# One load for film's weights, identity and columns; the sum of the keys ahead of a root; the mean square ahead of a burst's last heads

## The chip, the cores and the metric

The kernel runs on one Trainium2 chip, on all 8 of its cores, which share nothing: each core has 4 of the 32 batch elements. The metric is the device time in microseconds of the slowest core. Engines are named TensorE (PE, its weight loads PEld), VectorE (DVE), ScalarE (ACT), GpSimd (POOL) and SyncE (SP, which issues most of the DMAs here).

## The reference

It is one block of a conditioned transformer, with 128 tokens of 128 features in each batch element, 16 heads of 8 features, in float32.

```python
x = rmsnorm(tokens, attn_norm_w)
scale, shift = split(modulation @ film_w.T + film_b, 2)
x = x * (1.0 + 0.1 * tanh(scale))[:, None, :] + shift[:, None, :]
q, k, v = split(x @ qkv_w.T + qkv_b, 3)
q, k = apply_rope(q), apply_rope(k)
tokens = tokens + attention(q, k, v, valid keys) @ out_w.T + out_b
query = rmsnorm(tokens, sq_norm_w); src = rmsnorm(seq_tokens, s_norm_w)
attended = cross attention(query, src) @ mha_out_w.T + mha_out_b
update = attended * valid_rows
tokens = tokens + sigmoid([tokens, update] @ gate_w.T + gate_b) * update
h = rmsnorm(tokens, ffn_norm_w); g, val = split(h @ gu_w.T + gu_b, 2)
return tokens + (silu(g) * val) @ down_w.T + down_b
```

## The kernel before

Each engine has its own list of instructions, written out by hand, and semaphores tie the lists together. Nothing reorders them.

**The head of the kernel.** SyncE issues the loads in this order: the first half of x (two of the four batch elements), film's two weight blocks (part of `we`), the identity `eye`; then, when x has landed, the four query and key weights (`we`) and the rotary tables `turns`; then, when film's weights have landed, the second half of x and the value weights; then, behind `we` and `turns`, the rest. ScalarE issues two loads of its own ahead of all its work: the columns `col` (28 per partition: biases, norm weights, the modulation, and the columns that pick heads) and the mask, one row of 512 bytes read for each of the 128 partitions. The two queues run on the same DMA engines.

The first half of x is squared on ScalarE (line 664), which also makes the mean (line 741); GpSimd raises it to the power -1/2 (`root`, line 545), having built `pick` from a column first (line 617); VectorE multiplies x by it (`x_n`, `norm_x`, line 935); TensorE transposes the product with the identity (`turn`, line 247); ScalarE applies film on the way out of PSUM (`xm`, line 671); and TensorE makes rotated queries and keys of it (`rotated`, line 256). Film itself is two small products on TensorE (line 240), a tanh on ScalarE (line 750) and three small operations on VectorE (lines 941 to 946), which stand behind `x_n` in VectorE's list. TensorE's list begins with 8 matmuls on zeros (`warm_up`, line 232); 3 more stand behind the first transpose and 2 behind the first rotated products.

VectorE multiplies the rotated products by cosines and sines (`rope`, line 848), and the pairs are added on VectorE for the queries of batch element 0 and on GpSimd otherwise (`add_turned`, line 579). In GpSimd's list the keys' sum of batch element 0 stands behind the root of the second half of x.

**The bursts.** Attention, self and cross, is 8 units (a kind and a batch element), and TensorE's work on them is 17 bursts. A burst runs the first scores of one half unit (lines 301, 319) and the second, shifted scores of an earlier one (lines 311, 325) head by head, four heads each. Between bursts stand the transpose of the maxima (line 334), the weighting of the values (line 349) and dense products. In odd bursts from the fifth on TensorE also makes the mean square of a batch element's tokens (line 370), from squares that ScalarE makes (line 712), between the second and the third head; GpSimd takes the root (line 541), TensorE transposes it (line 376) into bank ("r2", n), VectorE makes the norm from it (line 892), and TensorE makes the cross query of it (`dense`, line 267) into the other of the two banks that `take` hands out in turn.

```python
if h == 2 and squares_of is not None:
    pe.wait_ge(sq2_set, squares_of + 1)
    mean_square(("ss2", squares_of), sq2[:, of(squares_of)])
```

Of the kernel before, what the change touches and what calls it, by code (L numbers as in the profile page):

```python
# [44 lines left out]

W_FILM, W_Q, W_QS, W_K, W_KS, W_V, N_EARLY = 0, 2, 3, 4, 5, 6, 7
W_OUT, W_CQ, W_CK, W_CV, N_MID = 0, 1, 2, 3, 4
# [6 lines left out]
N_C = C_CVB + 1  # L54
WARM_0, WARM_1, WARM_2 = 8, 3, 2
I_EYE, I_COS, I_SIN = 0, 1, 2

# [9 lines left out]

def build(nc, x_tok, x_feat, side_tok, mask, tables, cols, w_early, w_mid, w_late, gu_rows, out):
    with ExitStack() as ctx:
# [6 lines left out]
        def bank(name):  # L76
# [6 lines left out]
        mask_u8 = sb("mask_u8", [128, T], U8)  # L83
        eye = sb("eye", [128, 128])
        turns = sb("turns", [D, 2, S])
        col = sb("col", [D, N_C])
        we, wm, wl = sb("we", [D, N_EARLY, D]), sb("wm", [D, N_MID, D]), sb("wl", [D, N_LATE, D])
# [46 lines left out]
        x_in_s = [sem(f"x{p}_loaded") for p in range(PAIRS)]  # L134
        s_in_s, x_t_s, mask_s, eye_s, turns_s, col_s, wf_s, we_s, wv_s, wm_s, wl_s, gu_s = (sem(n) for n in (
            "side_loaded", "x_feat_loaded", "mask_loaded", "eye_loaded", "turns_loaded", "cols_loaded", "film_loaded",
            "early_loaded", "values_loaded", "mid_loaded", "late_loaded", "gu_rows_loaded"))
# [74 lines left out]
        def _(pe):  # L212
# [21 lines left out]
            def film():  # L234

                pe.wait_ge(wf_s, 16)
                pe.wait_ge(col_s, 16)
                to, done = take("film", 2)
                for n in range(2):
                    mm = pe.matmul(to[:, n * NB:(n + 1) * NB], we[:, W_FILM + n, :], col[:, C_COND:C_COND + NB],  # L240
                                   start=True, stop=True)
                mm.then_inc(done, 1)
# [26 lines left out]
            def burst(k, squares_of=None):  # L269
# [43 lines left out]
                for h in range(HT):  # L313
                    if h == 2 and squares_of is not None:
                        pe.wait_ge(sq2_set, squares_of + 1)
                        mean_square(("ss2", squares_of), sq2[:, of(squares_of)])
                    for n, j in a:
                        (ph, b), rows = divmod(n, NB), tile(j)
                        mm = pe.matmul(bank_of_a(n, j)[:, of(h)], by_head[ph][rows, b, h, :], keys[ph][rows, of(b)],  # L319
                                       start=False, stop=h == HT - 1)  # L320
                        if h == HT - 1:
                            mm.then_inc(a_done, 1)
                    for n, j in e:
                        (ph, b), rows = divmod(n, NB), tile(j)
# [93 lines left out]
            film()  # L418
            pe.wait_ge(eye_s, 16)
            pe.wait_ge(x_normed, 1)  # L420
            turn(("xm", 0), x_n, 0, PB, PB)
            warm_up(WARM_1)
            rotated(0, G2)
            rotated(1, G0)
            warm_up(WARM_2)
            for k in range(BURSTS - 5):
# [3 lines left out]
                if not even:  # L430
                    if k == 1:
                        pe.wait_ge(eye_set, 1)
                    turn_tops(half)
                    if k == 1:
                        rotated(3)
                    if n >= -1:
                        weigh(n + 1, 0)
                    if 0 <= n < NB:
                        turn_root(("r2", n), 2, n)
                    if n >= -1:  # L440
                        weigh(n + 1, 1)
                    if 0 <= n < NB:
                        taken(pe, ("r2", n))
                        dense(("cq", n), wm[:, W_CQ, :], norm2[:, of(n)])
                    if k == 3:
                        pe.wait_ge(s_normed, 1)
                        turn("side", s_n, 0, NB, 1)
                    continue
# [64 lines left out]
        def _(sp):  # L513
            sp.dma_start(x_in[:, 0:PB, :], x_tok[:, 0:PB, :]).then_inc(x_in_s[0], 16)
            sp.dma_start(we[:, W_FILM:W_Q, :], w_early[:, W_FILM:W_Q, :]).then_inc(wf_s, 16)
            sp.dma_start(eye[:, :], tables[:, I_EYE, :]).then_inc(eye_s, 16)
            sp.wait_ge(x_in_s[0], 16)
            sp.dma_start(we[:, W_Q:W_V, :], w_early[:, W_Q:W_V, :]).then_inc(we_s, 16)
            sp.dma_start(turns[:, :, :], tables[:, I_COS:I_SIN + 1, :]).then_inc(turns_s, 16)
            sp.wait_ge(wf_s, 16)  # L520
            sp.dma_start(x_in[:, PB:, :], x_tok[:, PB:, :]).then_inc(x_in_s[1], 16)
# [16 lines left out]
        def _(pool):  # L538
# [76 lines left out]
            pool.memset(v_pad[SELF][:, :, :], 0.0).then_inc(pads_set, 1)  # L615
            pool.wait_ge(col_s, 16)
            pool.tensor_copy(pick[:, :], col[:, C_PICK:C_PICK + 1].to_broadcast([128, 128])).then_inc(pick_set, 1)
# [6 lines left out]
            for ph in range(2):  # L624
                heads = v_pad[ph][:, :, :].rearrange("t b (n c) -> t (b n) c", c=52)
                pool.memset(heads[:, :, 16:17], 1.0).then_inc(pads_set, 1)
                pool.memset(heads[:, :, 35:36], 1.0).then_inc(pads_set, 1)
            pool.wait_ge(pads_set, 5)
            pool.wait_ge(mean_set[0], PAIRS)
            root(0, slice(PB, NB))  # L630
            pool.wait_ge(root_set[0], PAIRS)
            add_turned(0, (1,))
            add_turned(1)
# [25 lines left out]
        def _(act):  # L659
            act.dma_start(col[:, :], cols).then_inc(col_s, 16)  # L660
            act.dma_start(mask_u8[:, :], mask.to_broadcast([128, T])).then_inc(mask_s, 16)

# [75 lines left out]
            def mean_of_x(p):  # L738
# [3 lines left out]
                               ).then_inc(mean_set[0], 1)  # L742

            act.wait_ge(x_in_s[0], 16)
            for b in range(PB):
# [92 lines left out]
        def _(dve):  # L838
# [103 lines left out]
            dve.wait_ge(film_set, 1)  # L942
            dve.wait_ge(col_s, 16)
            dve.tensor_scalar(film_mul[:, :], film_th[:, :], col[:, C_ANW:C_ANW + 1], None, ALU.mult
# [77 lines left out]
def position_tables():  # L1022


    freqs = np.exp(np.arange(0, HD, 2, dtype=np.float32) * np.float32(-math.log(10000.0) / HD))
    angles = np.arange(S, dtype=np.float32)[None, :] * freqs[:, None]
    sign = np.tile(np.array([-1.0, 1.0], np.float32), HD // 2)[:, None]
    cos_rows = np.repeat(np.cos(angles), 2, axis=0)
    sin_rows = np.repeat(np.sin(angles), 2, axis=0) * sign
    return np.ascontiguousarray(np.stack(  # L1030
        [np.eye(128, dtype=np.float32), np.tile(cos_rows, (H, 1)), np.tile(sin_rows, (H, 1))], axis=1),
        np.float32)
# [63 lines left out]
```

## Time and profile before

| | us |
|---|---|
| median of the runs (2 runs, 88.33 to 88.45) | 88.39 |
| the profiled execution | 88.27 |
| its span, first to last instruction, core 5 | 86.4 |
| span of the fastest core, core 0 | 84.6 |
| TensorE busy, of that span | 77.2 |
| VectorE, ScalarE, GpSimd busy | 52.5, 45.3, 28.7 |

The rows are of core 5, the slowest, where they name no other. The device time holds some 1.9 us that the span doesn't. Rows of instructions give the start and the duration in us, the engine, the line and operation, what is written from what, the count, and in brackets how long the engine was idle before it and what ended that. SPq and ACTq are the issues of DMAs by SyncE and ScalarE. PEld is the weight load of TensorE. Ends of matmuls are modelled.

### The profile page before, as it was taken

The page shows a single profiled execution, that of the slowest core. Times are in us where ns is not written, and L with a number is a line of the kernel's source. Part 1 is how long each engine was busy: PE and PEld are TensorE (multiplying, and loading weights), DVE is VectorE, ACT ScalarE, POOL GpSimd, SP SyncE. Part 2 cuts the span into 40 slices and gives each one's busy share as a digit, 9 for nine tenths or more (in the row PEclk, how much of TensorE's full clock was granted, in tenths as well). Part 3 has the DMA queues.
Part 4 walks back from the last instruction along what each step waited for, and adds up shares of the span by engine and source line. Part 5 has one row for each costly group of instructions (what it writes and reads, how often), then busy time and mean ns, then how long its engine had stood idle before and what let it go on. Part 6 is the DMA issues. An engine that isn't in the chain of part 4 may idle for free.

```text
span 86.4 us, 2711 instructions; the slowest of 8 cores (84.6 to 86.4 us)
## 1 busy us (share of the span) xinstructions
PE 77.2 (89%) x1111; PEld 59.5 (69%) x1111; DVE 52.5 (61%) x132; ACT 45.3 (52%) x116; POOL 28.7 (33%) x63
## 2 busy tenths in 40 slices
PE   3926999799989999999999999798899999999970
PEld 1306596588958658868667567666786779889950
DVE  4510659899567478577777676677701677648340
ACT  2801638657798773772572572873628825521200
POOL 7840052756900225525524624604201300340000
PEclk9999999999999999999999999999999999999999
DMA  0786798800000000000000000000000000100111
GB/s 10 117 57 201 130 296 185 299 4 8 4 8 0 4 8 0 0 8 0 0 0 8 0 4 8 0 0 8 0 0 0 8 0 0 30 0 8 30 30 30
DMA packets 2484, 3.24 MB, mean 37 GB/s; under 512 B 412, under 2 KB 1820, under 8 KB 2472
## 3 DMA queue, kind: packets, MB, share of 16 engines
q1 hardware_dynamic: 2184, 2.99, 13.2%
q10 hardware_dynamic: 288, 0.08, 2.4%
q8 instruction: 9, 0.15, 0.6%
q14 instruction: 3, 0.02, 0.1%
HBM read 2.80 MB, written 0.26 MB: 35 GB/s over the span
## 4 chain that ended last, share of the span: by engine, by line
PE 67%; ACT 12%; DMA 7%; issue 5%; DVE 5%; SPq 0%; DVEq 0%
PE ps_a L319 10%; ACT probs L697 8%; DMA we<-w_early 7%; PE ps_o L349 7%; PE ps_b L325 5%; PE ps_g L256 5%; PE ps_g L399 4%; PE ps_g L319 4%; PE ps_g L267 4%; PE ps_a L301 3%; PE ps_g L413 3%; PE ps_b L399 2%; PE ps_g L262 2%; PE ps_b L311 2%; PE ps_g L247 2%
## 5 line engine op out<-in xcount | busy, mean ns | idle before, releaser
L697 ACT ACTIVATE probs<-ps_b 128x512 f32<-128x512 f32 x30 | 16.7, 594 | 12.3 <-PE ps_b L325 12.3
L325 PE MATMUL ps_b<-by_head,keys 32*128 32x128 f32 x240 | 17.7, 274 | 0.0
L862 DVE TENSOR_REDUCE top<-ps_a 128x4 f32<-128x512 f32 x21 | 13.9, 683 | 5.8 <-PE ps_a L319 3.2
L319 PE MATMUL ps_a<-keys,by_head 32*128 32x128 f32 x168 | 17.0, 275 | 0.0
L325 PEld LDWEIGHTS ps_b<-by_head,keys 32*128 32x128 f32 x240 | 16.2, 186 | 0.0
L319 PEld LDWEIGHTS ps_a<-keys,by_head 32*128 32x128 f32 x168 | 15.7, 186 | 0.2
L349 PE MATMUL ps_o<-probs,v_pad 128*32 128x128 f32 x256 | 10.3, 279 | 0.7 <-ACT probs L697 0.2
L541 POOL TENSOR_TENSOR rt<-ms,minus_half 128x1 f32<-128x1 f32 x8 | 4.4, 552 | 18.4 <-ACT ms L708 18.4
L319 PE MATMUL ps_g<-keys,by_head 32*128 32x128 f32 x72 | 10.1, 274 | 0.0
L319 PEld LDWEIGHTS ps_g<-keys,by_head 32*128 32x128 f32 x72 | 9.3, 186 | 0.1
L349 PEld LDWEIGHTS ps_o<-probs,v_pad 128*32 128x32 f32 x256 | 6.0, 109 | 2.9 <-ACT probs L697 1.8
L591 POOL TENSOR_TENSOR by_head<-cross_q,col 128x512 f32<-128x512 f32 x4 | 4.5, 1127 | 10.0 <-ACT cross_q L690 10.0
L862 DVE TENSOR_REDUCE top<-ps_g 128x4 f32<-128x512 f32 x9 | 6.2, 685 | 2.4 <-PE ps_a L319 2.4
L311 PE MATMUL ps_b<-top_t,ones_mask 32*128 32x512 bf16 x30 | 7.2, 385 | 0.4
L232 PE MATMUL ps_b<-warm 128*128 128x512 bf16 x13 | 5.8, 598 | 1.3 <-POOL warm L609 1.3
L256 PE MATMUL ps_g<-xm,we 128*128 128x128 f32 x32 | 6.0, 358 | 0.6 <-ACT xm L671 0.6
L256 PEld LDWEIGHTS ps_g<-xm,we 128*128 128x128 f32 x32 | 5.4, 261 | 1.6 <-issue 1.5
L301 PE MATMUL ps_a<-ones_mask,pick 32*128 32x512 bf16 x21 | 6.1, 383 | 0.2 <-ACT by_head L685 0.2
L870 DVE STREAM_TRANSPOSE turned<-ps_o 128x256 f32<-128x256 f32 x8 | 3.6, 450 | 4.4 <-PE ps_o L349 4.4
L703 ACT ACTIVATE top_t<-ps_g 128x512 bf16<-128x512 bf16 x8 | 4.8, 600 | 1.1 <-PE ps_g L334 1.1
L605 POOL CAST top_part<-top 128x16 bf16<-128x16 f32 x8 | 2.0, 254 | 9.1 <-DVE top L862 8.7
L545 POOL TENSOR_TENSOR rt<-ms,minus_half 128x2 f32<-128x2 f32 (+1 forms) x3 | 2.4, 814 | 7.4 <-ACT ms L741 6.5
(174 smaller groups left out, 162.0 us busy)
## 6 DMA issues: line engine op xcount, KB each, us to landing
wl<-w_late SPq DMA_DIRECT2D x1, 960.0 KB, 6.9
x_in<-x_tok SPq DMA_DIRECT2D x2, 128.0 KB, 2.4
we<-w_early SPq DMA_DIRECT2D x1, 256.0 KB, 4.9
s_in<-side_tok SPq DMA_DIRECT2D x1, 256.0 KB, 3.5
wm<-w_mid SPq DMA_DIRECT2D x1, 256.0 KB, 3.9
x_t<-x_feat SPq DMA_DIRECT2D x1, 256.0 KB, 4.9
out<-result SPq DMA_DIRECT2D x4, 64.0 KB, 1.6
we<-w_early SPq DMA_DIRECT2D x1, 128.0 KB, 5.9
```

The lines of the kernel that those rows point to most:

```text
L232: pe.matmul(ps_b[k % 2][:, :], warm[:, 0:128], warm[:, :], start=True, stop=True)
L256: mm = pe.matmul(to[:, of(i)], we[:, w, :], xm[:, of(b)], start=True, stop=True)
L301: pe.matmul(bank_of_a(n, j)[:, :].rearrange("q (h k) -> q h k", h=HT), pick[rows, :], ones_mask[rows, of(b)].unsqueeze(1).to_broadcast([QU ...
L311: pe.matmul(bank_of_b(n, j)[:, :], ones_mask[rows, of(b)], top_t[rows, n % 2, :], start=True, stop=False)
L319: mm = pe.matmul(bank_of_a(n, j)[:, of(h)], by_head[ph][rows, b, h, :], keys[ph][rows, of(b)], start=False, stop=h == HT - 1)
L325: mm = pe.matmul(bank_of_b(n, j)[:, of(h)], keys[ph][rows, of(b)], by_head[ph][rows, b, h, :], start=False, stop=h == HT - 1)
L349: mm = pe.matmul(ps_o[32 * c:32 * c + 32, u * 256:(u + 1) * 256].rearrange("p (b r q) -> p r b q", r=2, q=32)[:, r], v_pad[ph][:, b, at:at ...
L399: mm = pe.matmul(to[:, of(j)], wl[:, at + j, :], norm3[:, of(b)], start=False, stop=j == CH - 1)
L591: pool.tensor_tensor(by_head[CROSS][:, b, :, :], cross_q[:, of(b)].unsqueeze(1).to_broadcast([D, HT, S]), col[:, C_HEAD:C_HEAD + HT].unsqu ...
L697: act.activation(probs[:, n % 2, j * HT * S:(j + 1) * HT * S], bank_of_b(n, j)[:, :], ACT.Exp, scale=SCALE).then_inc(exp_done, 1)
L703: act.activation(top_t[:, n % 2, :], src[:, :].bitcast(BF16)[:, 0:HT * S], ACT.Copy).then_inc(taken_sem(("top", n)), 1)
L862: dve.tensor_reduce(top[:, n, HT * j:HT * (j + 1)], bank_of_a(n, j)[:, :].rearrange("p (h k) -> p h k", h=HT), AX.X, ALU.max, negate=True) ...
```

## The change

The film weights leave `w_early`, the identity leaves `tables`, and both go with the columns into one tensor `firsts` of 412 columns on 128 partitions, which SyncE loads as its second DMA, behind the first half of x. ScalarE's first DMA is then the mask. Who waited for the columns, film's weights or the identity waits for the one load, GpSimd's `pick` among them. The warm-up matmuls become 6, then 1 between film and the first transpose, 2 behind the transpose and 3 behind the first rotated products. On GpSimd the keys' sum of batch element 0 moves ahead of the root of the second half of x. The mean square of a burst moves from ahead of its third head to ahead of its fourth and last. The cross query's product goes into the bank of ("r2", n).

```diff
-W_FILM, W_Q, W_QS, W_K, W_KS, W_V, N_EARLY = 0, 2, 3, 4, 5, 6, 7
+W_Q, W_QS, W_K, W_KS, W_V, N_EARLY = 0, 1, 2, 3, 4, 5
+F_FILM, F_EYE, F_COL = 0, 2 * D, 3 * D
...
-WARM_0, WARM_1, WARM_2 = 8, 3, 2
+N_FIRST = F_COL + N_C
+WARM_0, WARM_1, WARM_2, WARM_3 = 6, 1, 2, 3
...
-        eye = sb("eye", [128, 128])
+        first = sb("first", [D, N_FIRST])
+        film_w, eye, col = first[:, F_FILM:F_EYE], first[:, F_EYE:F_COL], first[:, F_COL:]
...
             def film():
-                pe.wait_ge(wf_s, 16)
-                pe.wait_ge(col_s, 16)
+                pe.wait_ge(first_s, 16)
...
-                    if h == 2 and squares_of is not None:
+                    if h == HT - 1 and squares_of is not None:
                         pe.wait_ge(sq2_set, squares_of + 1)
...
             film()
-            pe.wait_ge(eye_s, 16)
+            warm_up(WARM_1)
             pe.wait_ge(x_normed, 1)
             turn(("xm", 0), x_n, 0, PB, PB)
-            warm_up(WARM_1)
+            warm_up(WARM_2)
             rotated(0, G2)
             rotated(1, G0)
-            warm_up(WARM_2)
+            warm_up(WARM_3)
...
-                        dense(("cq", n), wm[:, W_CQ, :], norm2[:, of(n)])
+                        dense(("cq", n), wm[:, W_CQ, :], norm2[:, of(n)], 1, held_at[("r2", n)][0])
...
             sp.dma_start(x_in[:, 0:PB, :], x_tok[:, 0:PB, :]).then_inc(x_in_s[0], 16)
-            sp.dma_start(we[:, W_FILM:W_Q, :], w_early[:, W_FILM:W_Q, :]).then_inc(wf_s, 16)
-            sp.dma_start(eye[:, :], tables[:, I_EYE, :]).then_inc(eye_s, 16)
+            sp.dma_start(first[:, :], firsts).then_inc(first_s, 16)
             sp.wait_ge(x_in_s[0], 16)
             sp.dma_start(we[:, W_Q:W_V, :], w_early[:, W_Q:W_V, :]).then_inc(we_s, 16)
-            sp.dma_start(turns[:, :, :], tables[:, I_COS:I_SIN + 1, :]).then_inc(turns_s, 16)
-            sp.wait_ge(wf_s, 16)
+            sp.dma_start(turns[:, :, :], tables).then_inc(turns_s, 16)
+            sp.wait_ge(first_s, 16)
...
-            pool.wait_ge(col_s, 16)
+            pool.wait_ge(first_s, 16)
             pool.tensor_copy(pick[:, :], col[:, C_PICK:C_PICK + 1].to_broadcast([128, 128])).then_inc(pick_set, 1)
...
             pool.wait_ge(pads_set, 5)
+            add_turned(0, (1,))
             pool.wait_ge(mean_set[0], PAIRS)
             root(0, slice(PB, NB))
             pool.wait_ge(root_set[0], PAIRS)
-            add_turned(0, (1,))
             add_turned(1)
...
-            act.dma_start(col[:, :], cols).then_inc(col_s, 16)
-            act.dma_start(mask_u8[:, :], mask.to_broadcast([128, T])).then_inc(mask_s, 16)
...
+            act.dma_start(mask_u8[:, :], mask.to_broadcast([128, T])).then_inc(mask_s, 16)
             act.wait_ge(x_in_s[0], 16)
...
             dve.wait_ge(film_set, 1)
-            dve.wait_ge(col_s, 16)
+            dve.wait_ge(first_s, 16)
```

## Rows read from the trace of the kernel before

**Rows 1.** Spans and granted clock of the cores.

```profile
core 0: 84.6 us, clock 0.980
...
core 5: 86.4 us, clock 1.000
```

**Rows 2.** Timeline, line 256's first weight load, on cores 0, 5, 6.

```profile
8.18 3.29 PEld L256 LDWEIGHTS ps_g<-xm,we 128*128 128x128 f32 x16 [0.54 <-DMA we<-w_early]
...
9.71 3.49 PEld L256 LDWEIGHTS ps_g<-xm,we 128*128 128x128 f32 x16 [0.67 <-issue]
...
8.39 3.71 PEld L256 LDWEIGHTS ps_g<-xm,we 128*128 128x128 f32 x16 [0.32 <-issue]
```

**Rows 3.** The chain that ended last, its beginning: start, duration, what.

```profile
0.74 0.38 SPq L514
...
1.18 5.91 DMA we<-w_early
```

**Rows 4.** DMA issues in the timeline, and loads: KB, us to landing.

```profile
1.17 0.45 ACTq L661 DMA_DIRECT2D mask_u<-mask  x1
1.65 0.42 SPq L516 DMA_DIRECT2D eye<-tables  x1
...
3.20 0.33 SPq L518 DMA_DIRECT2D we<-w_early  x1
...
7.10 0.33 SPq L521 DMA_DIRECT2D x_in<-x_tok  x1
...
we<-w_early SPq DMA_DIRECT2D x1, 256.0 KB, 4.9
...
mask_u<-mask ACTq DMA_DIRECT2D x1, 64.0 KB, 6.1
eye<-tables SPq DMA_DIRECT2D x1, 64.0 KB, 5.9
```

**Rows 5.** DMA queues, 4.0 to 4.5 us, then 2.0 to 2.5: packets, MB, share.

```profile
q10 hardware_dynamic: 18, 0.01, 77.6%
q1 hardware_dynamic: 16, 0.02, 8.7%
...
q1 hardware_dynamic: 104, 0.10, 63.6%
```

**Rows 6.** Timeline of core 6: film's products and the first transpose.

```profile
4.71 0.85 PE L240 MATMUL ps_g<-col,we 128*128 128x4 f32 x4
...
7.01 0.69 PE L247 MATMUL ps_g<-eye,x_n 128*128 128x128 f32 x2 [1.45 <-DMA eye<-tables]
```

**Rows 7.** Timeline, from the columns and film's weights to the scaled x.

```profile
3.79 0.29 POOL L617 CAST pick<-col 128x128 bf16<-128x128 f32 x1
...
4.45 0.72 POOL L545 TENSOR_TENSOR rt<-ms,minus_half 128x2 f32<-128x2 f32 x1 [0.36 <-ACT ms L741]
5.20 0.43 DVE L935 TENSOR_TENSOR x_n<-x_in,rt 128x256 f32<-128x256 f32 x1 [1.70 <-POOL rt L545]
...
7.13 1.01 PE L240 MATMUL ps_g<-col,we 128*128 128x4 f32 x4 [2.22 <-DMA we<-w_early]
```

**Rows 8.** Timeline, the keys' first sum and the first maxima.

```profile
12.58 0.46 POOL L579 TENSOR_TENSOR keys<-keys,sined_k 128x128 f32<-128x128 f32 x1
...
15.45 1.29 DVE L862 TENSOR_REDUCE top<-ps_a 128x4 f32<-128x512 f32 x2 [0.28 <-PE ps_b L319]
```

**Rows 9.** Timeline, the warm-ups behind the rotated products, and burst 0.

```profile
13.29 0.68 PE L232 MATMUL ps_b<-warm 128*128 128x512 bf16 x2
...
14.15 0.39 PE L301 MATMUL ps_a<-ones_mask,pick 32*128 32x512 bf16 x2 [0.18 <-ACT by_head L685]
```

**Rows 10.** Waits (total, times, longest), and a burst's end in the timeline.

```profile
PEld ps_g L370 <- ACT sq L728: 0.5, 2, 0.3
...
38.00 0.13 PEld L376 LDWEIGHTS ps_g<-eye,rt 128*128 128x128 f32 x1 [0.20 <-issue]
...
38.98 0.30 PEld L267 LDWEIGHTS ps_g<-norm,wm 128*128 128x128 f32 x2 [0.20 <-DVE norm L892]
```

More of the change, by code:

```diff
@@ L54 @@
 N_C = C_CVB + 1
-WARM_0, WARM_1, WARM_2 = 8, 3, 2
-I_EYE, I_COS, I_SIN = 0, 1, 2
+N_FIRST = F_COL + N_C
+WARM_0, WARM_1, WARM_2, WARM_3 = 6, 1, 2, 3
 GU_G, GU_VAL, GU_ONES, N_GU = 0, D, 2 * D, 2 * D + CH * S
@@ L65, in wait, with build @@
         eng.wait_ge(sem, value)
-def build(nc, x_tok, x_feat, side_tok, mask, tables, cols, w_early, w_mid, w_late, gu_rows, out):
+def build(nc, x_tok, x_feat, side_tok, mask, tables, firsts, w_early, w_mid, w_late, gu_rows, out):
     with ExitStack() as ctx:
@@ L83, in build @@
         mask_u8 = sb("mask_u8", [128, T], U8)
-        eye = sb("eye", [128, 128])
+        first = sb("first", [D, N_FIRST])
+        film_w, eye, col = first[:, F_FILM:F_EYE], first[:, F_EYE:F_COL], first[:, F_COL:]
         turns = sb("turns", [D, 2, S])
-        col = sb("col", [D, N_C])
         we, wm, wl = sb("we", [D, N_EARLY, D]), sb("wm", [D, N_MID, D]), sb("wl", [D, N_LATE, D])
@@ L134, in build @@
         x_in_s = [sem(f"x{p}_loaded") for p in range(PAIRS)]
-        s_in_s, x_t_s, mask_s, eye_s, turns_s, col_s, wf_s, we_s, wv_s, wm_s, wl_s, gu_s = (sem(n) for n in (
-            "side_loaded", "x_feat_loaded", "mask_loaded", "eye_loaded", "turns_loaded", "cols_loaded", "film_loaded",
+        s_in_s, x_t_s, mask_s, first_s, turns_s, we_s, wv_s, wm_s, wl_s, gu_s = (sem(n) for n in (
+            "side_loaded", "x_feat_loaded", "mask_loaded", "first_loaded", "turns_loaded",
             "early_loaded", "values_loaded", "mid_loaded", "late_loaded", "gu_rows_loaded"))
@@ L234, in film @@
             def film():
-                pe.wait_ge(wf_s, 16)
-                pe.wait_ge(col_s, 16)
+                pe.wait_ge(first_s, 16)
                 to, done = take("film", 2)
                 for n in range(2):
-                    mm = pe.matmul(to[:, n * NB:(n + 1) * NB], we[:, W_FILM + n, :], col[:, C_COND:C_COND + NB],
+                    mm = pe.matmul(to[:, n * NB:(n + 1) * NB], film_w[:, of(n)], col[:, C_COND:C_COND + NB],
                                    start=True, stop=True)
@@ L1030, in position_tables @@
     return np.ascontiguousarray(np.stack(
-        [np.eye(128, dtype=np.float32), np.tile(cos_rows, (H, 1)), np.tile(sin_rows, (H, 1))], axis=1),
+        [np.tile(cos_rows, (H, 1)), np.tile(sin_rows, (H, 1))], axis=1),
         np.float32)
@@ L1057 @@
         "tables": position_tables(),
-        "w_early": turned(*film_w, qkv_w[0], qkv_w[0][swapped], qkv_w[1], qkv_w[1][swapped], qkv_w[2]),
+        "w_early": turned(qkv_w[0], qkv_w[0][swapped], qkv_w[1], qkv_w[1][swapped], qkv_w[2]),
         "w_mid": turned(given["out_w"][:, kept], *in_w),
@@ L1080 @@
             "mask": np.ascontiguousarray(given["mask_BxS_bk0"][own].reshape(1, T)),
-            "cols": np.ascontiguousarray(np.concatenate(
-                [np.stack(columns, axis=1), given["cond_1024"][own].T, picks.astype(np.float32),
+            "firsts": np.ascontiguousarray(np.concatenate(
+                [*(w.T for w in film_w), np.eye(D, dtype=np.float32), np.stack(columns, axis=1), given["cond_1024"][own].T, picks.astype(np.float32),
                  np.stack([qkv_b[2][kept], in_b[2][kept]], axis=1)], axis=1)),
@@ L1088 @@
                            kind="ExternalInput").ap()
-            for name in ("x_tok", "x_feat", "side_tok", "mask", "tables", "cols", "w_early", "w_mid", "w_late",
+            for name in ("x_tok", "x_feat", "side_tok", "mask", "tables", "firsts", "w_early", "w_mid", "w_late",
                          "gu_rows")]
```

## The prediction

> **What bounds the kernel now.** I read the spans of the cores first. They differ by 1.8 us, from 84.6 us (core 0) to 86.4 us (core 5), and the slowest core is the one that is timed [rows 1]. Then I asked where the difference arises: TensorE loads its first query and key weight (line 256) at 8.18 us on core 0 and at 9.71 us on core 5 [rows 2]. From there to the end it is 76.42 us on core 0 (84.6 - 8.18) and 76.69 us on core 5. So the part behind that load costs all cores nearly the same, and the time is set by **how late the slowest core starts line 256**. The chain of waits of core 5 says what it starts late for: film's weights, issued at 1.18 us, take 5.91 us to land [rows 3]; SyncE, which waits for the same load, goes on at 7.10 us [rows 4]. From 7.10 us to line 256 it is 2.61 us.
>
> Why do 128 KB take that long? The mask's load, one row of 512 bytes read 128 times, is issued on ScalarE's queue at 1.17 us and lands 6.1 us later, at 7.27 us [rows 4]. In the queues' view ScalarE's queue (q10) has 18 packets in the half microsecond from 4.0 us, and they hold 77.6% of 16 engines: 0.776 x 16 x 0.5 / 18 = 0.34 us each. SyncE's queue (q1) passes 16 packets there, where it passed 104 from 2.0 to 2.5 us, at 0.05 us each [rows 5]. So while the mask is read the weights crawl, one packet for about one of the mask's. Core 6, on which film's products start at 4.71 us, shows that this stretch can be much shorter [rows 6].
>
> **Film's weights, identity and columns in one load.** SyncE's second load now carries 206 KB (412 columns of 4 bytes on 128 rows) in the place of 128 KB, of the identity's 64 KB behind it, and of the 14 KB of columns that were ScalarE's first load. The mask becomes ScalarE's first load: its issue moves from 1.17 us up to where x's first issue stands, 0.74 us [rows 3, 4], 0.43 us earlier. That is the good side: the crawl should end 0.43 us sooner. The bad side is that the crawl now begins beside x, not behind it. x's first half has 128 packets, as film's weights have. Bounds for its landing: 3.20 us as now, when ScalarE's and SyncE's waits for it end [rows 4], to 0.74 + 5.91 = 6.65 us, if it fares as film's weights do. I take about 5.3 us, nearer to the upper end, because the packets per half microsecond of 4.0 to 4.5 us, and not those of 2.0 to 2.5 us, are what a queue gets beside the mask.
>
> When does the combined load land? At the upper end where the identity lands now, since the bytes in front of it are the same: issued at 1.65 us, it takes 5.9 us [rows 4], so 7.55 us. At the lower end as film's weights on core 6, at 4.7 us. I take film's 7.10 us less the mask's 0.43 us: **6.67 us**.
>
> **The wait that this adds.** GpSimd builds `pick` from the columns (line 617) ahead of the root of x's first half (line 545). Now the columns are there early: pick starts at 3.79 us, behind a memset, and the root at 4.45 us [rows 7]. Afterwards pick waits for the combined load, and behind it on GpSimd stands the root; for the root waits VectorE's `x_n` (line 935), and behind that on VectorE stand film's three operations; for x_n waits TensorE's transpose, for that ScalarE's xm, for that line 256. So from the landing on: 0.07 us to start, pick 0.29, root to x_n 0.75 (5.20 - 4.45), x_n 0.43, 0.05 to TensorE [rows 7], and from the transpose to line 256 1.38 us (8.39 - 7.01 on core 6, where the identity and nothing else held the transpose) [rows 2, 6]. The sum is 2.97 us, against 2.61 us now. The film products and the one warm-up behind them (1.01 us and 0.34 us [rows 7, 9]) run beside pick, root and x_n. Line 256 starts at 6.67 + 2.97 = 9.64 us, against 9.71 us: **-0.07 us**.
>
> The second path, from x itself, is now 3.20 us to x_n's start at 5.20 us, 2.0 us, and 0.43 + 0.05 + 1.38 behind it: 3.86 us. With x at 5.3 us it gives 9.2 us, covered by the first; it decides from x at 5.8 us on. The third, the weights of line 256, which SyncE issues when x has landed: on core 0 they are already what line 256 waits for, at 8.18 us [rows 2]. They can't come earlier for this change, so 8.18 us is a floor, and they are issued 2.1 us later than now. From issue to landing they take 4.9 us today, in the crawl, and x's first half 2.5 us (0.74 to 3.20 us) [rows 3, 4]; so they land between 5.3 + 2.5 = 7.8 us and 5.3 + 4.9 = 10.2 us. I take some 8.3 us, near the lower end, since by then the mask is nearly through; that is hidden below 9.6 us, and at the upper end it would cost 0.6 us.
>
> **Warm-ups.** Two fewer at the start lie in idle time. One instead of none stands between film and the transpose, in the wait above; two instead of three behind the transpose, is less work on TensorE, but there line 256 waits for xm, so it counts for nothing. Three instead of two behind the first rotated products: on core 5 the two run from 13.29 us to 13.97 us and burst 0 starts at 14.15 us [rows 9], so a third at 0.34 us ends at 14.31 us, 0.16 us too late, and up to twice that on a core where a warm-up takes longer. The ends are modelled and the next matmul starts before them; I take 0 and keep +0.3.
>
> **Keys' sum ahead of the root.** On core 5 GpSimd's sum (line 579) starts at 12.58 us, when the root is over but also right when VectorE's product for it is ready, and its keys are there at 13.04 us, 1.1 us before burst 0 at 14.15 us [rows 8, 9]. Moving it in front gives nothing there. It pushes the root of the second half 0.46 us back at most, and x_n's second half behind it; VectorE's maxima still wait 0.28 us for TensorE at 15.45 us [rows 8], so at most 0.2 us of that would show. I take 0.
>
> **Mean square a head later** (four bursts). In the waits of the whole span the mean square (line 370) waits for squares of line 728 alone, twice, which belong to the feed-forward part; the four of line 712, of which the change speaks, don't appear [rows 10]. So that wait costs nothing now, and the gain is 0. The mean comes a head later; burst 0 takes 1.30 us for four heads and its opening (14.15 to 15.45 us [rows 8, 9]), so a head is 0.33 us at most. The cover is that TensorE weighs the first half of a unit's values before it transposes the root, and that transpose shows no wait on the root, only 0.20 us of TensorE's own [rows 10]. Without the cover the price were up to 4 x 0.33 = 1.3 us. **cq into the bank of r2**: line 267 starts after 0.20 us of idle time, put down to the norm; the root's transpose has the same 0.20 us with no releaser [rows 10]. It is TensorE's own, and taking another bank saves nothing: 0, at best 4 x 0.20 us.
>
> **The sum.** -0.07 + 0 + 0 + 0 + 0 = -0.07 us. The profiled execution took 88.27 us for a span of 86.4 us; less 0.07 us that is 88.20 us. The median of the runs is 0.12 us above it, at 88.39 us, and on the median the forecast is **88.3 us**.
>
> **The rivals.** (1) The crawl goes: fewer and longer packets, and the mask read while little else is in flight. For it speaks core 6 [rows 6]; against it, that the mask's packets themselves are as many as before. The load then lands at 4.7 us, pick's path ends at 7.7 us, and the weights' floor of 8.18 us decides: -1.53 us, 86.9 us. The Trainium skill (DMA: Bandwidth & Descriptors, section Rules for kernel authors) has a rule for this: coalesce many small transfers, as those under 64 KB are mostly overhead. No run here shows it yet.
>
> (2) Slower: x and the mask share the engines packet by packet until the mask is through, the combined load starts only then, and pick with the root waits behind it. It lands where the identity does now, at 7.55 us; 7.55 + 2.97 = 10.52 us, +0.81 us, 89.2 us. It decides as soon as the load lands after 6.74 us (9.71 - 2.97). For it speaks that nothing in the bytes is saved; against it the earlier issue of the mask. The Trainium skill (the same page, section Queues, rings and completion order) says that each engine goes round the queue rows that have work, packet by packet; by this rule x gets one turn for each of the mask's. The trace agrees in its 16 packets beside 18 [rows 5].
>
> (3) The 0.20 us in front of line 267 is a wait for the bank after all (ScalarE's copy of the tops): then four of them go, -0.8 us, 87.5 us. Against it speaks the same gap where nothing is awaited.
>
> **How the numbers follow.** Forecast 0.5, rival 1 0.2, rival 2 0.2, rival 3 0.1. The range takes in rival 1 (86.8) and rival 2 with the third warm-up's 0.3 us (89.5): 86.8 to 89.5 us. A 2% bound is 1.77 us, about what a measurement of this kernel tells from no change. Faster by that needs rival 1 and some of rival 3: 0.06. Slower by that needs the load to land after 8.5 us, a microsecond beyond rival 2: 0.05. Within: 0.89.
>
> **What would show it.** SyncE's go-ahead after the combined load at 6.7 us on the slowest core; x's squares on ScalarE starting near 5.3 us and not 3.2 us; pick directly in front of the root on GpSimd, both behind the landing; line 256 near 9.6 us, and the rest 76.4 to 76.7 us. The forecast is wrong if x lands at 3.2 us all the same, or if the bursts get shorter.

## The result, and the profile after

The changed kernel takes **88.78 us** (median of 27 runs, 88.12 to 89.27) against 88.14 us before (26 runs): a ratio of 1.0085, with an interval of 1.0066 to 1.0104. It is slower by some 0.7 us, where 0.07 us less was forecast (88.3 us, from a median of 88.39 us that rested on two runs). Medians are of all runs and ratios of the undisturbed ones alone, so in one experiment (ten warm-ups) the two stand apart.

In this profile the spans of the cores lie close together, 85.7 to 86.3 us [rows 1]. The profiled execution took 88.12 us, less than any other run of this kernel, so it shows the mechanism and not the typical landing.

```profile
core 3: 86.3 us, clock 1.000
core 4: 85.7 us, clock 0.980
core 5: 86.2 us, clock 1.000
```

The timeline of core 5, from the mask's issue to the last transpose and cross query of a burst [rows 2 to 4, 7 to 10]:

```profile
0.73 0.41 ACTq L741 DMA_DIRECT2D mask_u<-mask  x1
1.17 0.42 SPq L515 DMA_DIRECT2D first<-firsts  x1
5.00 0.33 SPq L517 DMA_DIRECT2D we<-w_early  x1
6.58 0.33 SPq L520 DMA_DIRECT2D x_in<-x_tok  x1
6.61 0.29 POOL L616 CAST pick<-first 128x128 bf16<-128x128 f32 x1 [2.77 <-DMA first<-firsts]
6.95 0.72 POOL L544 TENSOR_TENSOR rt<-ms,minus_half 128x2 f32<-128x2 f32 x1
7.70 0.42 DVE L933 TENSOR_TENSOR x_n<-x_in,rt 128x256 f32<-128x256 f32 x1 [4.21 <-POOL rt L544]
8.18 0.69 PE L247 MATMUL ps_g<-first,x_n 128*128 128x128 f32 x2
8.66 1.06 PE L233 MATMUL ps_b<-warm 128*128 128x512 bf16 x2
8.99 0.81 ACT L668 ACTIVATE xm<-ps_g,film 128x128 f32<-128x128 f32 x2 [1.07 <-PE ps_g L247]
9.56 2.91 PEld L256 LDWEIGHTS ps_g<-xm,we 128*128 128x128 f32 x16 [0.74 <-issue]
9.59 3.07 PE L256 MATMUL ps_g<-xm,we 128*128 128x128 f32 x16
12.43 0.45 POOL L578 TENSOR_TENSOR keys<-keys,sined_k 128x128 f32<-128x128 f32 x1 [4.35 <-DVE sined_k L846]
12.50 0.81 PE L233 MATMUL ps_b<-warm 128*128 128x512 bf16 x3
14.00 0.39 PE L301 MATMUL ps_a<-ones_mask,pick 32*128 32x512 bf16 x2 [0.69 <-ACT by_head L682]
15.30 1.29 DVE L860 TENSOR_REDUCE top<-ps_a 128x4 f32<-128x512 f32 x2
37.85 0.13 PEld L376 LDWEIGHTS ps_g<-first,rt 128*128 128x128 f32 x1 [0.20 <-issue]
38.83 0.30 PEld L267 LDWEIGHTS ps_g<-norm,wm 128*128 128x128 f32 x2 [0.20 <-DVE norm L890]
```

Its loads (KB, us from issue to landing) [rows 4], and its queues from 4.0 to 4.5 us [rows 5]:

```profile
first<-firsts SPq DMA_DIRECT2D x1, 206.0 KB, 5.4
mask_u<-mask ACTq DMA_DIRECT2D x1, 64.0 KB, 5.3
```

```profile
q10 hardware_dynamic: 19, 0.01, 32.5%
q1 hardware_dynamic: 14, 0.00, 2.5%
```

And its waits in the whole span [rows 10]:

```profile
PEld ps_g L267 <- DVE norm L890: 0.8, 4, 0.2
...
PEld ps_g L370 <- ACT sq L725: 0.5, 2, 0.3
```

Three things are to be seen. x lands at 5.00 us (3.20 us before) and the load at 6.58 us, 0.5 us behind the mask (0.73 + 5.3). From the landing pick, root, x_n, transpose, xm and the first product stand in one row, 3.0 us long. And behind the start of burst 0 nothing has moved: it starts at 14.00 us and the span ends 72.2 us later, as before (86.4 - 14.15). That difference is the measure for all that follows: on most cores of these kernels it is 72.2 to 72.3 us, so what a kernel gains or loses it has by the start of burst 0.

```
kernel, core           burst 0   span   difference
before, 0               12.42    84.6     72.2
before, 5               14.15    86.4     72.2
after, 4                13.54    85.7     72.2
after, 3                14.03    86.3     72.3
pick waits, 3           15.51    87.8     72.3
mask as rows, 3         10.36    82.6     72.2
```

### The profile page after: what moved, and what is told of

Its sections match the earlier page's. It is cut to its first block, busy times and chain, and to the rows that moved or that the text cites. A ratio compares the mean times of both kernels' runs of the same rounds, so it can differ in the third digit from the quotient of the medians.

```text
span 86.3 us, 2705 instructions; the slowest of 8 cores (85.7 to 86.3 us)
## 1 busy us (share of the span) xinstructions
PE 76.1 (88%) x1110; PEld 58.6 (68%) x1110; DVE 52.5 (61%) x132; ACT 45.2 (52%) x116; POOL 28.9 (34%) x63
## 4 chain that ended last, share of the span: by engine, by line
PE 65%; ACT 12%; issue 9%; DVE 6%; POOL 5%; POOLq 0%; DVEq 0%
PE ps_a L319 10%; ACT probs L694 8%; PE ps_o L349 7%; PE ps_b L325 5%; PE ps_g L256 5%; PE ps_g L399 4%; PE ps_g L319 4%; PE ps_g L267 4%; PE ps_a L301 3%; PE ps_g L413 3%; PE ps_b L399 2%; PE ps_g L262 2%; PE ps_b L311 2%; PE ps_g L247 2%; POOL v_pad L614 2%
## 5 line engine op out<-in xcount | busy, mean ns | idle before, releaser
L590 POOL TENSOR_TENSOR by_head<-cross_q,first 128x512 f32<-128x512 f32 x4 | 4.5, 1129 | 9.1 <-ACT cross_q L687 9.1
L233 PE MATMUL ps_b<-warm 128*128 128x512 bf16 x12 | 5.2, 564 | 1.3 <-POOL warm L608 1.3
L256 PEld LDWEIGHTS ps_g<-xm,we 128*128 128x128 f32 x32 | 4.9, 237 | 1.7 <-issue 1.6
L256 PE MATMUL ps_g<-xm,we 128*128 128x128 f32 x32 | 5.4, 329 | 0.6 <-ACT xm L668 0.6
L682 ACT ACTIVATE by_head<-full_q,first 128x128 f32<-128x128 f32 x10 | 3.2, 397 | 2.1 <-DVE full_q L851 2.1
```

The lines of the kernel that those rows point to most:

```text
L233: pe.matmul(ps_b[k % 2][:, :], warm[:, 0:128], warm[:, :], start=True, stop=True)
L256: mm = pe.matmul(to[:, of(i)], we[:, w, :], xm[:, of(b)], start=True, stop=True)
L590: pool.tensor_tensor(by_head[CROSS][:, b, :, :], cross_q[:, of(b)].unsqueeze(1).to_broadcast([D, HT, S]), col[:, C_HEAD:C_HEAD + HT].unsqu ...
```

## Experiments

All are timed in five rounds beside the kernel before. First the edits far from the loads.

**The body alone**: the kernel before with `HT - 1`, cq's bank and the keys' sum moved as in the change.

> The kernel before with only the changes behind its head: the mean square at the last head, cq's bank, the keys' sum ahead of the root. Theory (the loss arises in the head, before the first query and key product): ratio to before 1.000 within 0.002, 88.1 us. Rival (the body loses it: the mean square a head later is late for the norm four times): ratio 1.008, 88.8 us.

Measured 88.34 us, ratio 1.0035 (1.0011 to 1.0059): between the theory's 1.002 and the rival's 1.008. Burst 0 to the end is 72.3 us on core 5 (86.5 - 14.23), so in the body nothing is lost; the landings, which no edit of this kernel touches, are later in its profile (the identity at 8.15 us on core 5, 1.65 + 6.5; before 7.55 us). Whether the 0.35% is more than such landings stays open.

**The old warm-ups in the changed kernel.**

```diff
-WARM_0, WARM_1, WARM_2, WARM_3 = 6, 1, 2, 3
+WARM_0, WARM_1, WARM_2, WARM_3 = 8, 0, 3, 2
```

> The changed kernel with the warm-ups of the kernel before (8, none, 3, 2). Theory (the loads and pick's wait lose the time): as the changed kernel, ratio to before 1.008, 88.8 us, and the spread of granted clocks over the cores as in its runs (0.956 on one or two cores). Rival (fewer and later warm-ups lower the granted clock, which shows in the slowest cores' 0.956): ratio 1.000, 88.1 us, and cores at 0.956 rarer.

89.08 us, ratio 1.0109 (1.0086 to 1.0133). The loss doesn't come from the warm-ups. Cores with a clock near 0.956, which 19 of the changed kernel's 27 runs have, are in 3 of these 6 runs too; what they may cost is taken up in the section on why the prediction was wrong.

**The new warm-ups in the kernel before** (6, then 2 behind the transpose, 3 behind the rotated products).

> The kernel before with the new warm-ups alone (6 at the start, 2 behind the first transpose in the place of 3, 3 behind the first rotated products in the place of 2; none between film and the transpose). Theory (line 256 stands behind the warm-ups on TensorE, so one fewer brings it 0.35 us closer to the transpose, 1.41 us in the place of 1.76 us): ratio to before 0.996, 87.6 us where before is at 88.0. Rival (line 256 waits for xm, as predicted): ratio 1.000, 88.0 us.

88.28 us, ratio 1.001 (0.998 to 1.004). The theory's gain is there on most cores (first product 1.42 us behind the transpose on core 6, 8.75 - 7.33), and four of the eight give it back at burst 0. On core 3, the slowest in that profile (87.1 us), line 256 waits for xm, 1.74 us behind the transpose as before, so the rival holds there. Core 6, which gives the gain back:

```profile
12.29 1.47 PE L232 MATMUL ps_b<-warm 128*128 128x512 bf16 x3
12.31 0.69 ACT L685 ACTIVATE by_head<-full_q,col 128x128 f32<-128x128 f32 x2 [2.07 <-DVE full_q L853]
13.69 0.39 PE L301 MATMUL ps_a<-ones_mask,pick 32*128 32x512 bf16 x2
```

The queries by head are there at 13.00 us, but three warm-ups end near 13.7 us: 4.94 us from the first product to burst 0, where it is 4.41 us at equally slow products if no third warm-up stands in front.

Then the head's two suspects: pick's wait for the combined load, and the mask beside x. **Each is taken away alone, then both.** Pick behind the root:

```diff
-            pool.wait_ge(first_s, 16)
-            pool.tensor_copy(pick[:, :], ...).then_inc(pick_set, 1)
...
             pool.wait_ge(pads_set, 5)
+            pool.wait_ge(first_s, 16)
+            pool.tensor_copy(pick[:, :], ...).then_inc(pick_set, 1)
             add_turned(0, (1,))
```

> The changed kernel with pick built behind the root of x's first half and the memsets, ahead of the keys' sum, so that the root waits for x alone. Theory (the wait that the change adds is pick and the root behind the landing, 0.37 us longer than film's path was): line 256 at the landing + 2.6 to 2.7 us in the place of 2.98 us, 88.4 to 88.5 us, ratio to before 1.004. Rival (only the landing counts, the transpose waits for film's products and the identity anyway): 88.8 us, ratio 1.008.

88.91 us, ratio 1.0088 (1.0055 to 1.012): nothing gained. In its profile three cores start the first product 2.64 us behind the load, as expected, but on five it is now x that decides, 3.88 us behind its landing at 4.9 to 5.7 us.

The mask second, behind a load of the columns into a tile that nobody reads:

```diff
+            act.dma_start(spare[:, :], firsts[:, F_COL:]).then_inc(spare_s, 16)
             act.dma_start(mask_u8[:, :], mask.to_broadcast([128, T])).then_inc(mask_s, 16)
```

> The changed kernel with an extra load of 14 KB (the columns a second time, into a tile that nothing reads) ahead of the mask on ScalarE's queue, so that the mask is issued at 1.17 us as in the kernel before. Theory (the load can't land before the mask is through): x lands at 3.0 to 3.3 us again, the combined load 0.43 us later than in the changed kernel, line 256 as much later, 89.2 us, ratio to before 1.012. Rival (what loses is x, which crawls beside the mask): x early, line 256 earlier, 88.1 us, ratio 1.000.

88.84 us, ratio 1.0104 (1.0073 to 1.0134). The rival's 1.000 falls: x lands at 2.95 to 3.41 us again and nothing comes of it, as pick holds the root until the load is there (7.34 us on core 4). The theory's 1.012 lies within the interval, but its reason fell: the load can land before the mask, as core 4's did, at 7.3 us (1.18 + 6.1) with its mask at 7.8 us (1.17 + 6.6).

Both at once, the columns a load of their own that pick waits for, with the mask behind it:

```diff
-            sp.dma_start(first[:, :], firsts).then_inc(first_s, 16)
+            sp.dma_start(first[:, 0:F_COL], firsts[:, 0:F_COL]).then_inc(first_s, 16)
...
+            act.dma_start(first[:, F_COL:], firsts[:, F_COL:]).then_inc(col_s, 16)
             act.dma_start(mask_u8[:, :], mask.to_broadcast([128, T])).then_inc(mask_s, 16)
```

> The changed kernel with the columns as a load of their own again, first on ScalarE's queue with the mask second; film's weights and the identity stay one load. Pick and the root wait for the early columns again. Theory (film's chain now hangs on the last byte of the identity as well: landing + 2.65 us, where in the kernel before film's weights land first and the identity is followed by 1.8 us only): x at 3.1 us, the load at 5.5 to 7.4 us, 88.4 us, ratio to before 1.004 to 1.006. Rival (pick and the root behind the landing are the whole loss): as the kernel before with the new warm-ups, 87.6 us, ratio 0.996.

88.5 us, ratio 1.0037 (1.0003 to 1.0071). x_n runs at 4.95 to 5.27 us again, and over half of the loss is back. The rest fits the theory: film's path now waits for the identity's bytes too, and on core 0 the first product comes 2.64 us behind the load (8.49 - 5.85). Without the third warm-up behind the rotated products (`WARM_3 = 2`):

> The columns-apart kernel with two warm-ups in the place of three behind the first rotated products. Theory (at 0.43 us each the third holds burst 0 back where the first product is early: 4.7 to 5.0 us from the first product to burst 0 on three cores, 4.4 us else): at most 4.45 us on every core, 88.1 us, ratio to before 0.997 to 1.001. Rival (film's chain behind the identity's bytes is the rest of the loss): 88.5 us, ratio 1.004.

88.47 us, ratio 1.0021 (0.9998 to 1.0045): no longer told from the kernel before. First product to burst 0 is 4.41 us on all eight cores, as the theory had it, but the 0.4 us didn't come: the time isn't told from the three warm-ups' either, and the interval holds values of both the theory and the rival.

**Each cause alone, put into the kernel before.** Pick waits for the identity too:

```diff
             pool.wait_ge(col_s, 16)
+            pool.wait_ge(eye_s, 16)
```

> The kernel before with one wait more: pick waits for the identity's load too, so that the root and x_n stand behind the last landing as in the changed kernel; loads, order and warm-ups as before. Theory (this wait is one of two causes, each enough alone): line 256's first product at the identity's landing + 3.4 us in the place of 1.8 us, 89.0 to 89.6 us, ratio to before 1.012 to 1.018. Rival (the landing alone counts): 88.1 us, ratio 1.000.

89.54 us, ratio **1.0164** (1.0135 to 1.0192). Core 3 in its profile:

```profile
5.87 0.61 PE L240 MATMUL ps_g<-col,we 128*128 128x4 f32 x4 [1.13 <-DMA we<-w_early]
7.84 0.29 POOL L618 CAST pick<-col 128x128 bf16<-128x128 f32 x1 [3.99 <-DMA eye<-tables]
8.17 0.72 POOL L545 TENSOR_TENSOR rt<-ms,minus_half 128x2 f32<-128x2 f32 x1
8.92 0.42 DVE L936 TENSOR_TENSOR x_n<-x_in,rt 128x256 f32<-128x256 f32 x1 [5.43 <-POOL rt L545]
...
11.23 3.60 PE L256 MATMUL ps_g<-xm,we 128*128 128x128 f32 x16
```

Film's products are over at 6.48 us; pick, held by the identity, is what everything stands behind, and the first product comes 3.4 us after pick starts.

The mask first, the columns on SyncE's queue behind x:

```diff
-            act.dma_start(col[:, :], cols).then_inc(col_s, 16)
...
+            sp.dma_start(col[:, :], cols).then_inc(col_s, 16)
             sp.dma_start(we[:, W_FILM:W_Q, :], w_early[:, W_FILM:W_Q, :]).then_inc(wf_s, 16)
```

> The kernel before with the mask as ScalarE's only and first load; the columns go to SyncE's queue, between x and film's weights; pick waits for the columns as before. Theory (the mask beside x is the other cause): x lands at 4.5 to 6.3 us in the place of 3.0 to 3.4 us, the first product at x + 4.2 us, 88.6 to 88.9 us, ratio to before 1.006 to 1.010. Rival (the mask is through 0.43 us earlier, and so is the identity): 87.7 us, ratio 0.995.

88.72 us, ratio **1.0084** (1.0051 to 1.0118). Core 0 in its profile:

```profile
5.60 0.31 ACT L664 ACTIVATE junk<-x_in 128x128 bf16<-128x128 f32 x1 [3.14 <-DMA x_in<-x_tok]
...
6.21 0.29 POOL L618 CAST pick<-col 128x128 bf16<-128x128 f32 x1 [2.37 <-DMA col<-cols]
...
6.84 0.72 POOL L546 TENSOR_TENSOR rt<-ms,minus_half 128x2 f32<-128x2 f32 x1 [0.34 <-ACT ms L741]
...
9.89 2.65 PE L256 MATMUL ps_g<-xm,we 128*128 128x128 f32 x16
```

x is squared from 5.60 us on, where ScalarE began by 3.2 us before, and the root waits 0.34 us for the mean with pick built. So it is on four cores. On the other four the columns, which crawl as well, let pick end last or level with the mean: there this kernel doesn't part x from pick.

**The changed kernel again**, for a second profile.

> The changed kernel once more, unchanged, beside the next three on one chip, and for a second profile of it. Theory (the combined load lands half a microsecond behind the mask, and how long the mask takes, 4.3 to 6.6 us so far, differs from execution to execution): 88.8 us; in the profile the load's landing is the mask's landing + 0.4 to 0.6 us on every core, and line 256's first product the load's landing + 3.0 us. Rival (the landing belongs to the load itself): no such tie to the mask's landing.

88.94 us, ratio 1.0121 (1.0087 to 1.0155). On all 8 cores, as on the 8 of the first profile, the load lands 0.4 to 0.6 us behind the mask. Cores 1 and 2 in this profile, of 86.9 and 86.7 us:

```profile
6.34 0.33 SPq L517 DMA_DIRECT2D we<-w_early  x1
...
7.01 0.29 POOL L616 CAST pick<-first 128x128 bf16<-128x128 f32 x1 [3.16 <-DMA first<-firsts]
...
7.59 0.72 POOL L544 TENSOR_TENSOR rt<-ms,minus_half 128x2 f32<-128x2 f32 x1 [0.29 <-ACT ms L738]
...
10.20 3.38 PEld L256 LDWEIGHTS ps_g<-xm,we 128*128 128x128 f32 x16 [0.75 <-issue]
10.23 3.54 PE L256 MATMUL ps_g<-xm,we 128*128 128x128 f32 x16
...
7.09 0.33 SPq L520 DMA_DIRECT2D x_in<-x_tok  x1
...
10.07 2.80 PEld L256 LDWEIGHTS ps_g<-xm,we 128*128 128x128 f32 x16 [0.75 <-issue]
10.10 2.96 PE L256 MATMUL ps_g<-xm,we 128*128 128x128 f32 x16
```

Core 2 (the last three rows) waits for the load: 7.09 + 3.01 us. Core 1 waits for x: it lands at 6.34 us, the root waits 0.29 us for its mean with pick already built, and the first product comes 3.89 us behind it.

**The mask as 128 rows.** What makes the mask crawl? The changed kernel, with the mask written out 128 times in memory:

```diff
-            act.dma_start(mask_u8[:, :], mask.to_broadcast([128, T])).then_inc(mask_s, 16)
+            act.dma_start(mask_u8[:, :], mask).then_inc(mask_s, 16)
...
-            "mask": np.ascontiguousarray(given["mask_BxS_bk0"][own].reshape(1, T)),
+            "mask": np.ascontiguousarray(np.repeat(given["mask_BxS_bk0"][own].reshape(1, T), 128, axis=0)),
```

> The changed kernel with the mask held in memory as 128 equal rows, each read once, in the place of one row read 128 times; bytes, packets and order as before. Theory (it is the one row that holds up everything on the other queue): x lands at 3.0 to 3.3 us in the place of 4.5 to 5.4, the combined load at 4.5 to 5.0 us in the place of 6.1 to 6.6, line 256 at 7.5 to 8.0 us, 86.8 to 87.3 us, ratio to before 0.985 to 0.99. Rival (the mask's packets take turns with x's, whatever rows they read): x at 4.5 to 5.4 us as now, 88.8 us, ratio 1.008.

**87.03 us**, ratio 0.9873 (0.984 to 0.9906). Core 5's loads, the same bytes as above:

```profile
first<-firsts SPq DMA_DIRECT2D x1, 206.0 KB, 3.1
mask_u<-mask ACTq DMA_DIRECT2D x1, 64.0 KB, 3.0
```

5.3 us for the mask became 3.0 us, and 5.4 us for the load 3.1 us. The same in the kernel before, in the changed kernel with pick behind, and in the kernel before with two warm-ups behind the transpose:

> The kernel before with the mask as 128 equal rows, each read once. Theory (without the one row nothing crawls, and the merged load is then worth next to nothing): x at 3.2 us decides, x_n at 5.2 us, line 256's first product at 7.4 us, 87.0 us, ratio to before 0.987, as the changed kernel with the same mask. Rival (the merge is worth something once the crawl is gone): 87.5 us or more, ratio 0.993 or above, against 87.0 us for the changed kernel with that mask.

> The changed kernel with the mask as 128 rows and pick built behind the root, the likely best. Theory (on most cores x's path decides by then; only a core whose load lands late, as one did at 5.63 us, gains the 0.35 us of pick and the root): 86.7 to 87.0 us, ratio to before 0.983 to 0.987. Rival (the landing's path with pick is what decides on all cores): 86.6 us or less.

> The kernel before with the mask as 128 rows and two warm-ups behind the transpose in the place of three. Theory (1.41 us in the place of 1.76 us from transpose to first product on the cores whose products are slow): 85.9 to 86.0 us, ratio to before 0.977. Rival (xm or the weights then hold the first product, or the cores lose it in slower products): 86.25 us as with three, ratio 0.981.

86.25 us (0.9812, 0.978 to 0.9843), 86.33 us (0.9818, 0.9788 to 0.9848) and 86.42 us (0.981, 0.9765 to 0.9856). **The three aren't told apart**, so once the mask doesn't crawl the merged load has nothing left to gain. The first is faster than both its theory and its rival had it. The second came out as its rival had it, below 86.6 us: pick behind the root is worth about 0.5% there (0.9818 against 0.9873, with intervals that just touch). For the third neither theory nor rival is excluded. Without memory for 128 rows, can the mask come later? Its load moves behind `mean_of_x(0)`:

> The kernel before with the mask's load issued behind the mean of x's first half on ScalarE, at about 4.2 us in the place of 1.17 us, still one row read 128 times. Theory (the row holds up what is in flight beside it, then the query and key weights and the tables, which have 2 us to spare): film's weights and the identity land by 4.5 us, line 256 at 7.5 to 8.5 us, 86.5 to 87.0 us, ratio 0.983 to 0.989. Rival (the late mask, landing at 9 to 10 us, holds VectorE's rope and the ones behind it): 88 us or more, ratio 1.00.

93.2 us, ratio 1.0452 (1.0363 to 1.0541): the rival, and worse. On core 6 the mask lands at 9.88 us, VectorE's rope and ScalarE's masks (line 734) stand behind it, and burst 0 starts at 14.35 us; 77.75 us follow, not 72.2 us (92.1 us in all). Last, the pause of TensorE ahead of film:

> The kernel before with the mask as 128 rows, ten warm-ups at the start in the place of eight, and two behind the transpose in the place of three. Theory (where TensorE had no pause before film, its rotated products took 2.0 us, and 3.2 to 3.4 us where it paused 0.3 to 0.6 us there; ten warm-ups close the pause): all cores take 2.0 us, spans near 83.0 us on all cores, 85.0 to 85.3 us, ratio to before 0.967 to 0.970. Rival (the pause and the duration only go together, or the added warm-ups hold film up by as much): 86.2 us, ratio 0.980.

Its median is 87.15 us, ratio 0.9757 (0.9695 to 0.9819), not told from the 0.9812 of eight warm-ups. The products do take 2.0 us on six cores (on three with eight warm-ups), but film waits for the added warm-ups, on cores 1 and 5 to 5.56 us, though its weights are there by 4.1 us.

## Why the prediction was wrong, step by step

**What bounds the kernel: right.** The rest from line 256 on is 76.6 to 76.7 us after the change too (86.2 - 9.56 on core 5).

**The step that failed: the landing of the combined load**, "film's 7.10 us less the mask's 0.43 us: 6.67 us". With the mask at 7.27 - 0.43 = 6.84 us this puts the load 0.17 us ahead of the mask, where film's weights were. Measured, it lands 0.4 to 0.6 us behind the mask on all 16 cores of the two profiles. All 206 KB have to land, so the place to measure from was the identity, the last of the old loads: 7.55 - 0.43 = 7.12 us. The second profile has 7.09 us on core 2, and 7.12 + 2.97 = 10.09 us is where line 256 comes (the first product at 10.10 us, its weights at 10.07 us), 0.36 us behind the 9.71 us before [rows 2]. On core 1, the slowest of that profile, the same error sits in x's landing, taken at 5.3 us: it lands at 6.34 us, and the prediction's own 3.86 us behind it give the measured 10.20 us, +0.49 us.

The first profile (6.58 us on core 5, line 256 at 9.56 us) agrees with the forecast by luck: its mask took 5.3 us and not the 6.1 us of before, which hides that the load came late behind it. In four profiles of kernels with this load (the changed one twice, with the old warm-ups, with pick behind) the last core has it at 6.61, 7.09, 7.28 and 6.99 us. Rival 2's mechanism, which decides from 6.74 us on as written, is thus the one that the runs show, with about half of its 0.81 us at line 256.

In time the medians differ by 0.64 us. The run of the second profile (88.76 us) is a typical one, with +0.49 us, and the profiled run of the kernel before (88.27 us) was 0.13 us above the median: together 0.62 us. What no kept trace of the changed kernel shows are cores with a low clock: in 19 of its 27 runs one to three cores have a mean granted clock of 0.955 to 0.961, and in 18 of these the slowest core is one of them (the kernel before has a core below 0.97 in 8 of 69 runs beside the experiments). In the traces of other kernels that have such a core nothing is lost behind the start of burst 0 where the clock was up again by then (core 3 of the kernel in which pick waits for the identity: 72.3 us follow), and 0.5 us where it wasn't (core 2 of the kernel with the columns as a load of their own: at 0.50 until 14 us, burst 0 at 13.37 us, 72.7 us follow). The 8 runs without one have a median of 88.65 us, still 0.5 us above the kernel before. Runs with such a core have 88.91 us; whether the 0.26 us are the clock's, or the clock only goes with late landings, stays open.

**The added wait: right in size** (2.97 us forecast, 2.98 us measured), and set against the wrong neighbour. The 2.61 us were film's path on one core. Where the identity lands last, as on core 5 in the body's profile, only 1.8 us follow it (8.15 to 9.95 us), as x_n is long done. So moving pick and the root behind the last landing costs more than the 0.36 us written down; alone, in the kernel before, 1.64% (some 1.4 us).

**x's path: the rule was right, x was placed too early.** It was to decide from 5.8 us on and was taken at 5.3 us. In the second profile x lands at 5.75 to 6.34 us on three cores. The mask ahead of x, with the columns slowed by it too, costs 0.84% in the kernel before; x's own share isn't parted from theirs. The two causes overlap: either one alone holds x_n at 6.5 to 8.9 us (4.9 to 5.2 us before), so that removing one shows nothing, and the changed kernel loses less than the sum of both. It also has the forecast's good side: its load lands at 6.1 to 7.1 us, the identity in the kernel before at 6.4 to 7.6 us.

The Trainium skill (DMA: Bandwidth & Descriptors, section Queues, rings and completion order) has each DMA engine go round the queue rows that have work, packet by packet. The trace agrees, roughly: SyncE's queue moves 14 packets beside 19 of the mask's.

**The weights of line 256: right.** In the first profile they and the tables have landed by 7.9 to 9.1 us (8.3 us forecast for the weights) and are hidden. On core 2 they are named as the end of its wait, at 9.21 us, but its 0.74 us of idle time are those of the other cores.

**Warm-ups: zero by two errors.** One fewer behind the transpose "counts for nothing", I wrote; it brings 0.35 us (1.41 us for 1.76 us) where TensorE's own work holds line 256, and nothing where xm does. The third behind the rotated products was bounded at +0.3 us; it costs up to 0.53 us (4.94 - 4.41) where TensorE's products are slow. In the kernel before the ratio of 1.001 shows neither.

**Keys' sum, mean square, cq's bank: zero in the profile, as forecast.** The 0.8 us in front of line 267 and the 0.5 us in front of line 370 stand unchanged, so rival 3 falls. The body's 0.35% in time is unexplained, as said.

**Rival 1** had the right price for a crawl that goes (86.9 us; measured 87.03 us), by luck, and the wrong edit: merging loads doesn't end it. Its floor of 8.18 us fell, as without the crawl the weights come earlier too (line 256 at 6.83 to 7.45 us on seven cores of the changed kernel with the mask as rows); what decided was core 4, whose load came at 5.63 us: 5.63 + 2.98 = 8.61 us. The Trainium skill (the same page, section Rules for kernel authors) advises to coalesce small transfers. The runs don't bear that out here: without the crawl one load (87.03 us, or 86.33 us with pick behind) is not faster than the three that it replaces (86.25 us).

## What to carry to other kernels

A merged load lands when its last byte does: measure it from the last of the loads that it replaces, and list for each part who waited for that part alone; what was early (here the columns, for pick, for the root) is late from then on. Where two waits end within some tenths of each other, undoing one shows nothing; put each alone into the kernel before to see its price. Look at how a small load reads memory before moving it about: reading one row for all 128 partitions cost the kernel before 1.9% (0.9812 without it).

## What the runs showed of the hardware

- **One row read 128 times is slow for everybody.** 64 KB from one row of 512 bytes took 4.3 to 6.9 us at its early issue, with SyncE's queue held to 14 packets beside 19 of the mask's in half a microsecond; the same 64 KB from 128 rows took 2.5 to 4.8 us, and 2.6 to 3.1 us in the changed kernel. Both move 0.07 MB in 144 packets on that queue in the changed kernel. That it is the row's place in memory, and not something else in the repeated read, is not shown.
- **The same products take 2.0 us or 3 us and more, and the granted clock doesn't tell which.** Three cores of the kernel before with the mask as rows, film's products and the sixteen of line 256; first core 0, then core 4, both without a pause ahead of film, then core 6, with 0.63 us:

```profile
4.70 0.85 PE L240 MATMUL ps_g<-col,we 128*128 128x4 f32 x4
...
7.16 2.02 PE L256 MATMUL ps_g<-xm,we 128*128 128x128 f32 x16 [0.41 <-ACT xm L671]
...
4.70 0.85 PE L240 MATMUL ps_g<-col,we 128*128 128x4 f32 x4
...
7.31 2.94 PE L256 MATMUL ps_g<-xm,we 128*128 128x128 f32 x16
...
5.54 1.01 PE L240 MATMUL ps_g<-col,we 128*128 128x4 f32 x4 [0.63 <-DMA we<-w_early]
...
8.16 3.18 PE L256 MATMUL ps_g<-xm,we 128*128 128x128 f32 x16
```

  The expectation of the ten warm-ups took the pause for what sorts them. It isn't: core 4 is slow without one, and core 3, with 0.23 us, took 2.02 us. What does is open. The granted clock reads 1.00 on all of them throughout; and on core 3 of the kernel in which pick waits for the identity, where it reads 0.50 from 8 to 14 us, the products took 3.60 us, no longer than the 3.75 us of core 5 of the kernel before, which reads 1.00.
- **With the mask late, the bursts themselves got slower.** Core 6 of the kernel with the mask's load behind `mean_of_x(0)`, where TensorE had stood idle for 3 us ahead of burst 0; stretches with their length, busy times of the engines and, third from the end, the granted clock:

```profile
10.00:12.00 2.00, 1.33 (x9) 0.83 (x8) 1.93 (x7) 0.93 (x5) 0.00 (x0) 1.00 0.99 330
...
14.00:16.00 2.00, 1.65 (x28) 1.62 (x32) 0.82 (x4) 0.27 (x1) 1.57 (x4) 0.50 0.77 320
...
26.00:28.00 2.00, 2.00 (x24) 1.77 (x21) 1.14 (x2) 1.06 (x2) 1.27 (x2) 0.67 0.00 0
```

  At 0.50 (1.2 GHz) TensorE ran the first bursts, until 26 us and beyond; that the 5.5 us beyond 72.2 us are lost there fits, but no run parts it from other causes. On core 5 the clock stayed at 1.00 and the span was 85.1 us. The idle time alone doesn't decide it: core 4 stood idle for 3.73 us ahead of burst 0, its clock stayed at 1.00, and 72.25 us followed.
